# SiLU on ScalarE, convolution taps read from PSUM, paired merge products and new orders in an eight-core delta-rule attention kernel

**Profile.** The page is one execution under the profiler, slowest core; times in us unless marked ns, Lnnn a source line. Parts: engine busy times, 40 slices in busy tenths (PEclk is TensorE's granted clock), DMA queues, the critical chain, the costliest instruction groups (busy, mean ns, idle before and its releaser), DMA issues. The chain is left out here.

```text
span 276.1 us, 4346 instructions; the slowest of 8 cores (269.6 to 276.1 us)
## 1 busy us (share of the span) xinstructions
PE 218.6 (79%) x1413; PEld 160.6 (58%) x1413; DVE 211.5 (77%) x522; ACT 117.1 (42%) x241; POOL 119.5 (43%) x202
## 2 busy tenths in 40 slices
PE   8489755194798078999999887599899969999974
PEld 2265523082566034977876565399585667678952
DVE  2725888989999999879779939977989978646532
ACT  1417982552112256562626781143236363602510
POOL 9050047456068888834788889100101500114010
PEclk9757799579599759999999997689999999999989
DMA  6994030040530011624002002410024300000221
GB/s 144 304 317 146 13 98 0 7 114 1 118 111 2 0 48 28 198 44 110 2 4 77 7 17 59 99 58 0 4 76 131 97 2 2 1 1 2 76 78 38
DMA packets 25107, 18.18 MB, mean 66 GB/s; under 512 B 18876, under 2 KB 20860, under 8 KB 25084
## 3 DMA queue, kind: packets, MB, share of 16 engines
q1 hardware_dynamic: 25084, 17.90, 22.9%
HBM read 15.43 MB, written 2.46 MB: 65 GB/s over the span
## 5 line engine op out<-in xcount | busy, mean ns | idle before, releaser
L963 DVE SCALAR_TENSOR_TENSOR cacc<-xr,cwt,cacc 128x256 f32<-128x256 f32 (+3 forms) x72 | 48.2, 677 | 3.3 <-ACT cacc L788 2.5
L540 PE MATMUL bank<-xnT,wt 128*128 128x259 f32 (+1 forms) x96 | 37.4, 531 | 13.4 <-ACT cacc L788 9.1
L540 PEld LDWEIGHTS bank<-xnT,wt 128*128 128x128 f32 x96 | 19.4, 217 | 24.3 <-issue 18.5
L460 POOL TENSOR_TENSOR QT<-QT,er 128x512 f32<-128x512 f32 x8 | 10.3, 1284 | 25.0 <-PE bank L578 14.4
L347 POOL TENSOR_TENSOR blkt<-xall,c 128x126 f32<-128x126 f32 (+22 forms) x31 | 14.3, 461 | 12.6 <-DMA c<-diag 10.4
L787 ACT COPY xr<-bank 128x259 f32<-128x259 f32 (+1 forms) x24 | 10.7, 444 | 15.6 <-PE bank L540 6.0
L347 POOL TENSOR_TENSOR blkt<-blkU,blkB 128x126 f32<-128x126 f32 (+22 forms) x31 | 14.2, 458 | 6.3 <-DMA blkB<-diag 3.9
L615 PE MATMUL bank<-wot,outs 128*128 128x256 f32 x64 | 16.7, 413 | 0.1
L746 PE MATMUL bank<-ffn_low 128*128 128x256 bf16 x72 | 10.7, 316 | 6.5 <-DVE raws L1160 5.7
L804 ACT ACTIVATE QT<-cacc 128x256 f32<-128x256 f32 x16 | 6.6, 416 | 21.1 <-DVE cacc L963 18.3
L551 PE MATMUL bank<-wg,xnT 128*128 128x512 f32 x32 | 15.1, 599 | 0.2 <-DMA wg<-in_wgate 0.2
(11 more groups left out here) (235 smaller groups left out, 583.9 us busy)
## 6 DMA issues: line engine op xcount, KB each, us to landing
wt<-in_wa SPq DMA_DIRECT2D x4, 512.0 KB, 4.0
wg<-in_wgate SPq DMA_DIRECT2D x4, 512.0 KB, 5.1
wot<-in_wo SPq DMA_DIRECT2D x4, 512.0 KB, 4.1
wt<-in_wa SPq DMA_DIRECT2D x4, 256.0 KB, 4.6
diag<-BP SPq DMA_DIRECT2D x16, 64.0 KB, 2.0
blkB<-diag SPq DMA_DIRECT2D x2, 512.0 KB, 4.7
c<-diag SPq DMA_DIRECT2D x2, 512.0 KB, 4.2
U<-tri_d SPq DMA_DIRECT2D x32, 32.0 KB, 2.1
```

Source lines behind the costliest of these rows:

```text
L460: pool.tensor_tensor(q, q, er[i][:, :], ALU.mult).then_inc(C["qt"].sem(n), 1)
L540: mm = pe.matmul(bank("P", t, n)[:, 0:SEQ - lo], wt[:, t, kk, :], xnT[:, kk, lo:SEQ], start=(kk == 0), stop=(kk == KD - 1))
L963: dve.scalar_tensor_tensor(a, b, cwt[:, n, t, 3 - d:4 - d], a, ALU.mult, ALU.add).then_inc(C["conv"].sem(n), 1)
```

**Timings so far.**

| what | value |
|---|---|
| time, median of 3 runs | 276.34 us (276.3 to 277.17) |
| profiled execution, span of the slowest core | 276.1 us |
| spans of the eight cores | 269.6 to 276.1 us |
| busy: TensorE (PE), VectorE (DVE), ScalarE (ACT), GpSimd (POOL) | 218.6, 211.5, 117.1, 119.5 us |
| mean granted TensorE clock, by core | 0.894 to 0.918 |
| second half of the gate's SiLU on VectorE (L977), 8 | 5.5 us, 682 ns each |
| taps on VectorE (L963), 72 | 48.2 us, 677 ns each |
| far-below test on GpSimd (L504), the two of 128x1408 | 8.2 us, 4121 ns each |
| chain that ended last: PE, DVE, issue, DMA | 20%, 10%, 3%, 3% of the span |

**Reference program.**

```python
# x: (4, 512, 256); H=16 heads, HKV=4, DK=DV=128
xn = layernorm(x)
qkv = silu(causal_dwconv(xn @ qkv_w.T, conv_w))          # 4 taps
q, k, v = split(qkv); q = l2norm(q) * DK**-0.5; k = l2norm(k)
alpha = exp(log_sigmoid(xn @ gk_w.T) / 16); beta = sigmoid(xn @ b_w.T)
def step(S, t):                                            # over 512 tokens
    S = S * alpha[t]
    S = S + k[t] outer ((v[t] - k[t] @ S) * beta[t])
    return S, q[t] @ S
g = (xn @ g_w.T)
o = o * rsqrt(mean(o*o) + eps) * out_norm_w * silu(g)
s = o @ o_w.T
f = ternary(w3) @ (sigmoid(ternary(w1) @ xn) * (ternary(w2) @ xn))
return x + s * silu(f)
```

**Change tried.** SiLU, in the convolution, the gate and the feed-forward gate, was a Tanh on ScalarE and a product on VectorE; it becomes one Silu on ScalarE, and factors of 2 and 4 in later constants go. The copy of each projection to xr goes; the taps read the projection from its PSUM bank, which comes free after the third tap. Lc now puts its products on partitions 64 to 127 of its bank, and the products Lc/Ld, Ld/Le and Le/Lf of different chunks are issued alternately (Mb, Mc, Md), one on each half of the columns. Two of three moves of Ld go from VectorE to ScalarE. The far-below test goes from GpSimd to VectorE. The banks come from a table, which lends the accumulator's bank until the first output projection. The rows of the inverted blocks are laid out otherwise in DRAM, and four DMAs in place of eight bring them back. The orders of all engines are new.

```diff
 ORDER (after: all lists are new; ScalarE's:)
+        XT0.0 Zexp.0 Fsum0.0 P0.0 Zdec0.0 P1.0 H0.0 P2.0 Fsum1.0 H1.0 P3.0 TK.0 H2.0 P4.0 H3.0 P5.0 Fsum2.0 H4.0
+        P0.1 Fsum3.0 E0.0 E1.0 E2.0 E3.0 H5.0 P1.1 Zdec1.0 H0.1 P2.1 TV.0 TK.1 H1.1 P3.1 G0.0 H2.1 QR0.0 QR1.0
+        Fu0.0 E0.1 E1.1 E2.1 E3.1 G1.0 P4.1 TV.1 Fu1.0 Fu2.0 Fu3.0 H3.1 Fu4.0 P5.1 Fu5.0 SQ0.0 H4.1 P0.2 H5.1
+        SQ1.0 H0.2 SQ0.1 TK.2 Lc0.0 P1.2 Lc1.0 Ld0.0 Fd0.0 Fd1.0 P2.2 Le0.0 Lf0.0 H1.2 Le1.0 Rb0.0 Ld1.0 Rd0.0
...
-    P=("raw", lambda j: j + 1), ...
+    P=("conv", lambda j: 3 * j + 3), ...
+PAIRS = dict(Mb=(("Lc", 1), ("Ld", 0)), Mc=(("Ld", 1), ("Le", 0)), Md=(("Le", 1), ("Lf", 0)))
...
-                    sp.dma_start(tri_d, blkU[p]).then_inc(C["tuw"].sem(n), 16)
+                    sp.dma_start(tri_d.rearrange("r p t -> p r t"), blkU[p]).then_inc(C["tuw"].sem(n), 16)
...
-                        for q in range(2):
-                            dst = U[p][32 * b + q:32 * b + 32:2, :]...[:, :, 32 * b:32 * b + 32]
-                            src = tri_d.rearrange("(b u q) r t -> b q r u t", b=4, q=2)[b, q]
-                            sp.dma_start(dst, src).then_inc(C["ur"].sem(n), 16)
+                        dst = U[p][32 * b:32 * b + 32, :]...[:, :, 32 * b:32 * b + 32]
+                        src = tri_d.rearrange("r (q b u) t -> b (r q) u t", b=4, q=2)[b]
+                        sp.dma_start(dst, src).then_inc(C["ur"].sem(n), 16)
...
+                def lc_ld(n, p, _):
+                    lc_ready(n, p, 1)
+                    ld_ready(n, p, 0)
+                    for j in range(8):
+                        upper = lc_unit(n, p, 1, j)
+                        if j == 7:
+                            upper.then_inc(C["x32"].sem(n), 1)
+                        lower = ld_unit(n, p, 0, j)
+                    lower.then_inc(C["z32"].sem(n), 1)
...
-                    act.copy(xr[t % 2][:, 0:w], b[:, 0:w])
                     act.activation(cacc[t % 2][:, 0:w - lo], b[:, lo:w], ACT.Identity,
                                    scale=cwt[:, n, t, 3:4]).then_inc(C["raw"].sem(n), 1)
...
-                    act.activation(silu_at(n, t), src, ACT.Tanh, scale=0.5).then_inc(C["th"].sem(n), 1)
+                    act.activation(silu_at(n, t), src, ACT.Silu).then_inc(C["silu"].sem(n), 1)
...
+                def ld(n, p, c):                                  # ScalarE
+                    wait(act, C["u64"], n, c + 1)
...
+                    act.copy(u[0:32, :, 32:64], z[0:32, :, 0, :])
+                    act.copy(u[64:96, :, 96:128], z[32:64, :, 1, :]).then_inc(C["uc"].sem(n), 1)
...
-                            a, b = cacc[t % 2][:, d:SEQ], xr[t % 2][:, 0:SEQ - d]
+                            a, b = cacc[t % 2][:, d:SEQ], b[:, 0:SEQ - d]       # b is the bank of P
...
-                    dve.scalar_tensor_tensor(dst, dst, 1.0, src, ALU.add, ALU.mult).then_inc(C["silu"].sem(n), 1)
-                    dve.scalar_tensor_tensor(g, g, 1.0, bank("G", i, n)[:, :], ALU.add, ALU.mult)...
...
-                    dve.tensor_copy(u[0:32, :, 32:64], z[0:32, :, 0, :])
                     dve.transpose(t64[32:64, :, 0:32], z[0:32, :, 0, :])
-                    dve.tensor_copy(u[64:96, :, 96:128], z[32:64, :, 1, :])
...
                     for dst, src, l, r, done in ternary_parts(j):
+                        dve.tensor_scalar(l, src, nthr[0:r, j:j + 1], None, ALU.is_lt).then_inc(f_below, 1)
```

More of the change, by code:

```diff
@@ L84 @@
[L84 to L88, removed]
@@ new lines @@
+        XT0.0 XT1.0 Zlin.0 P0.0 Zsum.0 P1.0 P2.0 P3.0 Zrow.0 TK.0 P4.0 P5.0 P0.1 P1.1 GR.0 P2.1 E0.0 Fsum0.0
+        E1.0 E2.0 E3.0 G0.0 TK.1 QR0.0 QR1.0 TV.0 P3.1 E0.1 P4.1 Fu0.0 GR.1 E1.1 G1.0 P5.1 TV.1 P0.2 E2.1 E3.1
+        Fu1.0 Fu2.0 Fu3.0 Fu4.0 Fu5.0 P1.2 QK0.0 SQ0.0 Fd0.0 Fd1.0 SQ1.0 SQ0.1 P2.2 TK.2 Lc0.0 Mb.0 SQ1.1 Mc.0
+        QR0.1 QR1.1 Md.0 GR.2 Rb0.0 QK1.0 Rd0.0 E0.2 E1.2 Ra1.0 Lf1.0 E2.2 Rb1.0 QK0.1 E3.2 Rd1.0 G0.1 P3.2
+        Ra2.0 P4.2 P5.2 Rb2.0 QK1.1 QR0.2 Rc2.0 Rd2.0 Lc0.1 Ra3.0 Mb.1 Rb3.0 Mc.1 Rc3.0 P0.3 Md.1 P1.3 P2.3
@@ new lines @@
+        QR1.2 Rb0.1 G1.1 TK.3 Rd0.1 GR.3 Ra1.1 P3.3 P4.3 SQ0.2 Rb1.1 TV.2 E0.3 E1.3 E2.3 E3.3 Rd1.1 QK0.2 G0.2
+        Ra2.1 Lc0.2 Lf1.1 Mb.2 OT0.0 Rb2.1 Mc.2 OT1.0 Md.2 Rc2.1 Rd2.1 Rb0.2 OUT0.0 Ra3.1 G1.2 Rd0.2 Rb3.1
+        OUT1.0 Ra1.2 TV.3 Rc3.1 Lf1.2 Rb1.2 P5.3 Rd1.2 QR0.3 QK1.2 SQ1.2 QR1.3 Ra2.2 Lc0.3 Mb.3 Rb2.2 Mc.3 Rd2.2
+        Md.3 Rc2.2 Rb0.3 Lf1.3 Rd0.3 Ra3.2 Ra1.3 OT0.1 QK0.3 OT1.1 Rb1.3 Rb3.2 Rd1.3 SQ0.3 SQ1.3 QK1.3 Ra2.3
+        OUT0.1 Rb2.3 Rc3.2 Rd2.3 Rc2.3 G0.3 Ra3.3 OUT1.1 Rb3.3 OT0.2 OT1.2 Rc3.3 OUT0.2 OUT1.2 G1.3 OT0.3 OT1.3
@@ new lines @@
+    dve="""
+        XT1.0 Zlog0.0 Zlog1.0 Ca0.0 Cb0.0 Cc0.0 Zdec0.0 Ca1.0 Cb1.0 Zsplit.0 Cc1.0 Ca2.0 Cb2.0 Cc2.0 Ca3.0 Cb3.0
+        Cc3.0 SK.0 Ca4.0 Cb4.0 Cc4.0 Ca5.0 Cb5.0 GR.0 Cc5.0 Ca0.1 Fth.0 Cb0.1 BB0.0 BB1.0 BB2.0 BB3.0 Ft0.0
+        Cc0.1 Ca1.1 Ft1.0 IV0.0 IV1.0 Cb1.1 IV2.0 Cc1.1 IV3.0 IV4.0 Ca2.1 IV5.0 Cb2.1 IV6.0 SK.1 Cc2.1 Ft2.0
+        IV7.0 IV8.0 GR.1 IV9.0 BB0.1 IV10.0 Ca3.1 IV11.0 Fu0.0 IV12.0 BB1.1 IV13.0 IV14.0 Cb3.1 IV15.0 Cc3.1
+        IV16.0 BB2.1 IV17.0 BB3.1 IV18.0 Fu1.0 IV19.0 Fu2.0 IV20.0 IV21.0 Fu3.0 IV22.0 Fu4.0 IV23.0 IV24.0
+        IV25.0 Fu5.0 IV26.0 IV27.0 IV28.0 IV29.0 IV30.0 Ca4.1 Cb4.1 SQ0.0 Cc4.1 Ca5.1 Cb5.1 QK0.0 Cc5.1 Ca0.2
+        Cb0.2 Cc0.2 Lt.0 SK.2 SQ1.0 SQ0.1 Ld0.0 Ca1.2 Cb1.2 Cc1.2 Ld1.0 Ca2.2 QK1.0 GR.2 Ra1.0 BB0.2 Cb2.2 Cc2.2
+        QK0.1 Rd1.0 BB1.2 BB2.2 BB3.2 Ra2.0 Lt.1 SQ1.1 Rd2.0 Ca3.2 Ra3.0 Cb3.2 Cc3.2 Ld0.1 Ld1.1 Rs2.0 Ca4.2
+        Cb4.2 Cc4.2 Ca5.2 Cb5.2 Cc5.2 Ca0.3 Cb0.3 Cc0.3 Rs3.0 QK1.1 Ca1.3 Cb1.3 Cc1.3 SK.3 Ca2.3 Cb2.3 Ra1.1
+        Cc2.3 GR.3 FN.0 BB0.3 BB1.3 BB2.3 BB3.3 Rd1.1 Lt.2 Ra2.1 SQ0.2 FS0.0 FS1.0 Ld0.2 IV0.3 IV1.3 IV2.3 IV3.3
+        IV4.3 IV5.3 Ld1.2 IV6.3 IV7.3 IV8.3 IV9.3 IV10.3 IV11.3 IV12.3 IV13.3 IV14.3 IV15.3 Rd2.1 IV16.3 IV17.3
+        IV18.3 IV19.3 Ra3.1 IV20.3 IV21.3 IV22.3 IV23.3 IV24.3 IV25.3 IV26.3 IV27.3 IV28.3 IV29.3 IV30.3 Ca3.3
+        Ra1.2 Cb3.3 Cc3.3 Rs2.1 Ca4.3 Cb4.3 Cc4.3 Rs3.1 Rd1.2 Lt.3 FN.1 QK0.2 Ca5.3 Ra2.2 Ld0.3 Ld1.3 Cb5.3
+        QK1.2 Cc5.3 FS0.1 Rd2.2 SQ1.2 FS1.1 Ra1.3 Ra3.2 QK0.3 Rd1.3 Rs2.2 Ra2.3 Rs3.2 FN.2 Rd2.3 FS0.2 SQ0.3
+        Ra3.3 FS1.2 QK1.3 SQ1.3 Rs2.3 Rs3.3 FN.3 FS0.3 FS1.3 END.0""",
@@ L139 @@
 FREED = dict(
-    P=("raw", lambda j: j + 1), G=("gate", lambda j: j + 1), GR=("gr", lambda j: 1), TV=("vn", lambda j: 1),
+    P=("conv", lambda j: 3 * j + 3), G=("gate", lambda j: j + 1), GR=("gr", lambda j: 1), TV=("vn", lambda j: 1),
     TK=("nk", lambda j: 1), E=("e", lambda j: j + 1), SQ=("qs", lambda j: j + 1), QK=("pt", lambda j: j + 1),
-    QR=("eq", lambda j: j + 1), OT=("ot", lambda j: j + 1), Lc=("xe32", lambda j: j + 1), Ld=("u64", lambda j: j + 1),
+    QR=("eq", lambda j: j + 1), OT=("ot", lambda j: j + 1), Lc=("xe32", lambda j: j + 1), Ld=("uc", lambda j: j + 1),
     Le=("xe64", lambda j: j + 1), Lf=("uf", lambda j: j + 1), Ra=("rr", lambda j: j), Rb=("ye", lambda j: j + 1),
@@ L147, with homes @@
 BANKS = 7
-def ring():
-    uses = [(name, j, n, slot) for name, j, n in program("pe") if name in FREED for slot in range(1 + (name == "Fu"))]
-    return uses, {use: at for at, use in enumerate(uses)}
+PAIRS = dict(Mb=(("Lc", 1), ("Ld", 0)), Mc=(("Ld", 1), ("Le", 0)), Md=(("Le", 1), ("Lf", 0)))
+HOME = """
+    010102340105263104357027534630217567102025470245024705643177147650621262762172672172632052545415
+    471275463572505123564540540576753675653035356336563136205366536454316460653260630466261266356622"""
+def homes():
+    uses = [(name, j, n, slot) for stage, k, n in program("pe") for name, j in PAIRS.get(stage, ((stage, k),))
+            if name in FREED for slot in range(1 + (name == "Fu"))]
+    digits = [int(d) for d in "".join(HOME.split())]
+    assert len(digits) == len(uses)
+    home, before, last = {}, {}, {}
+    for use, b in zip(uses, digits):
+        home[use], before[use] = b, last.get(b)
+        last[b] = use
+    return home, before, last.get(BANKS)
 def run(engine, stages):
@@ L221, in attention_kernel @@
         cwt = sb("cwt", [P, NG, 6, 4])
-        xr, cacc = two("xr", SEQ), two("cacc", SEQ)
+        cacc = two("cacc", SEQ)
         er = two("er", CW)
@@ L287, in attention_kernel @@
         s_cum, s_g, s_w, s_rt, s_split = sem("cumsum_ready"), sem("G_steps"), sem("weights_ready"), sem("rows_transposed"), sem("split_steps")
-        s_eg, s_wv, s_rows = sem("decays_ready"), sem("norm_weight_halved"), sem("rows_stored")
+        s_eg, s_rows = sem("decays_ready"), sem("rows_stored")
         f_w, f_sum, f_tot, f_lo = (sem(x) for x in ("ffn_w_loaded", "abs_sums", "abs_totals", "split_low"))
         f_thr, f_below, f_q = (sem(x) for x in ("thresholds_ready", "far_below_marked", "ternary_ready"))
-        f_up, f_th, f_hid, f_dn, f_tg, f_g = (sem(x) for x in (
-            "up_ready", "up_tanh", "hidden_ready", "down_ready", "down_tanh", "ffn_gate_ready"))
+        f_up, f_th, f_hid, f_dn, f_g = (sem(x) for x in (
```

(161 more changed lines are left out.)

77 lines of the change are left out of this document (24 added, 53 removed).

**Estimate beforehand.** No single engine was taken to bound the kernel: VectorE set the early pace, TensorE and VectorE were both nearly full late. 276.3 - 4 - 2 (VectorE) - 5 (pairs) - 2.6 (issues) + 3 (tables) = about 266 us, range 254 to 277.

**Outcome.** New time over old: 1.059, so slower.

| what | before | changed kernel |
|---|---|---|
| time, median (lowest to highest, runs) | 276.32 us (273.37 to 277.17, 4) | 292.21 us (291.81 to 292.64, 4) |
| ratio, 95% interval | | 1.059 (1.053 to 1.065) |
| profiled execution, and the span of its slowest core | span 276.1 us | 291.81 us, span 290.0 us |

A forecast was written before the change was run, and what follows sets the result against it.

The forecast's parts named there:

- The path of the inverted blocks: Last group's chain, placement of the inverses: four fewer DMA issues of about 0.64 us each, 2.6 us off.
- VectorE loses 22 us net: SiLU, gates and Ld moves lose about 26 us, far-below tests add 4 to 5; time gains 4 early, 2 late.
- Table loads: ScalarE changing between Silu, Exp and Tanh: about 17 more loads, 22 us, mostly absorbed; 3 us charged at 20 to 40 us.
- Pairs: Alternated merge products on TensorE, three quarters of about 37 us paired: 5 to 8 us off, 5 us in the sum.
- The way to a slower kernel: Table loads in the chains before the inversions delay each group by four loads: about 281 us; slower had chance 0.14.

**Why the prediction was wrong.**

The forecast was 266 us, and 292.2 were measured. **The main cause is one DMA, the load of the diagonal blocks, whose outermost dimension became 2.** With that load alone cut into two DMAs of 64 rows, and all else as changed, the kernel took 262.95 us, so the load as changed cost 29.3 us. The kernel before with only the new layout of the inverted blocks took 298.5 us with the load as changed and 274.2 us with the load cut in two. In the changed kernel's trace the load moved 512 KB at 50 GB/s with about a tenth of the DMA engines' time busy. From its issue to the first step that uses it, it took 12.5 to 15.3 us in each of the four groups, against 4.9 to 8.4 us with the load cut in two, ahead of the inversion from which the group's merge and recurrence start. These delays added up: the first steps of the four inversions came 9.0, 17.5, 21.4 and 28.6 us later than with the load cut in two, and the end 29.1 us later.

The Trainium skill has this in "DMA: Bandwidth & Descriptors", under why a DMA increments its semaphore by 16: the number of engines is the largest up to 16 that divides the slowest dimension of size above one on both sides, and its rules for kernel authors name "a leading zero-stride broadcast of c copies" as a case. By that rule the old load, 64 rows outermost, gives 16 engines, and the new one gives two, which are 1.3 tenths of 16; the trace, with a DMA share of 0.11 from 192 to 205 us, agrees.

The prediction, point by point:

- *The path of the inverted blocks: four DMA issues fewer, 2.6 us off.* **This is the step that failed.** It counted the issues and left the transfers at their old durations. The load's edit stood in the full diff, but the sum has no term for it; a term that stood at nothing measured 29.3 us. The issues themselves were well judged: the kernel before with the new layout and the load in two DMAs had a ratio of 0.991 (0.988 to 0.995) to the kernel before, 2.4 us, near the 2.6 us. The traces show where it comes from: in the last group the stored inverses had landed at 214.85 us and the placed ones at 222.52 us before, 7.7 us, and at 229.70 and 233.58 us after, 3.9 us.
- *VectorE loses 22 us net, worth 6 us of time.* It lost 35.8 us of busy time. The far-below tests, put at 4 to 5 us, cost 3.4. Two more savings were in no term: the taps cost 8.0 us less (48.2 to 40.2), and the steps of the inversions on VectorE 6.9 us less (38.3 to 31.4). What this was worth in time no run shows by itself.
- *Table loads: 17 more, 22 us of ScalarE, charged 3 us.* There were 13 more, 16.7 us; none of the six Tanh activations needed one, neither the first, which followed an Exp, nor the five after a Silu. The loads cost nothing that could be measured: with Tanh in place of Silu and three loads left, the changed kernel took 293.9 us against 292.2, and with the diagonal load cut in two 263.7 against 263.0. ScalarE is busy for less than half of the span, so they probably fell into its waits; that was not followed up in the trace.
- *Pairs: 5 us, from 5 to 8 us off TensorE if two halves overlap in part.* The halves overlap in full, and the four kinds of products fell from 36.3 to 26.6 us. But with the diagonal load cut in two, issuing the products one after the other took 264.5 us and alternating them 263.0, so in time the pairs are worth between nothing and 3 us.
- *The way to a slower kernel:* four table loads in each group's chain, 281 us. It named the wrong mechanism and was 11 us short; but the delay did arise ahead of each inversion, as it said, in a DMA and not in table loads.

With the load cut in two, the changed kernel is 276.3 x 0.954 = 263.6 us, 12.7 us faster than before, and the forecast's gain was 10.6 us. That the rest came out within 3 us of 266 is in part luck: the tables were charged 3 us too much and the pairs some 2 to 5 us, and the other edits gave more than the 6 us put on VectorE. Of the 12.7 us, the new layout accounts for 2.4 and the pairs for at most 3. The rest belongs to SiLU, taps, moves, banks and new orders together, and no run takes them apart. What sank the forecast was a line of the diff that was not read for cost.

**What to carry to other kernels.**

In every DMA that a diff touches, read the order of the dimensions, not only bytes, packets and the number of DMAs. Outermost belongs a dimension that many DMA engines can share, and a repetition inside it. Here 64 rows outermost with the repetition inside took 4.2 and 4.7 us, and a repetition of 2 outermost 12.5 us or more. Where the layout needs the repetition outside, as here, one DMA for each copy cures it: two DMAs of 64 rows landed after 3.9 and 5.4 us. When all engines do less and the kernel is slower, look at the waits for DMAs, and at whether the DMA engines are busy for only a tenth while the packets are large. Busy time on an engine that is half idle, such as sixteen table loads here, is worth an experiment before it is worth a fear.

**What the runs showed of the hardware that was not expected.**

**Taps from PSUM run undisturbed beside GpSimd.** The middle tap of k and v, by form, before and after:

```profile
L963 DVE SCALAR_TENSOR_TENSOR cacc<-xr,cwt,cacc 128x510 f32<-128x510 f32 x8 | 8.9, 1119 | 0.1
```

```profile
L1021 DVE SCALAR_TENSOR_TENSOR cacc<-bank,cwt,cacc 128x510 f32<-128x510 f32 x8 | 6.0, 746 | 0.2
```

In the kernel before, one of them took 3.58 us while GpSimd ran the two larger far-below tests, 8.2 us in all (start us, us):

```profile
42.99 8.23 POOL L504 TENSOR_SCALAR outs<-raws,nthr 128x1408 bf16<-128x1408 f32 x2 [4.02 <-DVE nthr L1150]
...
47.53 3.58 DVE L963 SCALAR_TENSOR_TENSOR cacc<-xr,cwt,cacc 128x510 f32<-128x510 f32 x1
```

The Trainium skill ("SBUF — State Buffer"), under who interferes with whom, says that a VectorE instruction with two SBUF inputs contends with a GpSimd instruction that reads SBUF, and that one with at most one SBUF input, outside the two-port modes, does not. The traces fit it. Before, cacc and xr were both in SBUF: of the 48 taps of 128x256, the 30 that ran mostly beside a GpSimd instruction took 618 ns in the mean, and the other 18 took 480. With the bank in place of xr, 17 ran mostly beside GpSimd and took 480 ns, the other 31 took 479, and all 72 taps fell from 48.2 to 40.2 us. The far-below test had also left GpSimd, and no run here changed the taps alone; but in the changed kernel the taps beside GpSimd's inversion steps were not slowed either, 478 to 483 ns, where before they took 505 to 609.

**The far-below test is 3.7 times as fast on VectorE:** 1116 ns for 128x1408 against 4121 ns on GpSimd, where it ran beside VectorE's taps.

```profile
L1197 DVE TENSOR_SCALAR outs<-raws,nthr 128x1408 bf16<-128x1408 f32 x2 | 2.2, 1116 | 0.0
```

**Two column halves overlap fully.** In the changed kernel, Ld and Le alternated, at full clock (TensorE's records, start us, us):

```profile
241.40 0.22 PE L655 MATMUL bank<-T,BP 128*64 128x64 f32 x1
241.45 0.22 PE L646 MATMUL bank<-U,X 128*64 128x64 f32 x1
241.46 0.22 PE L655 MATMUL bank<-T,BP 128*64 128x64 f32 x1
241.51 0.22 PE L646 MATMUL bank<-U,X 128*64 128x64 f32 x1
241.52 0.22 PE L655 MATMUL bank<-T,BP 128*64 128x64 f32 x1
```

A pair of records starts about every 0.058 us, and the stage's 32 records last 1.15 us from the first start (241.00) to the last end (242.15). In the kernel before, 16 records of one product lasted just as long:

```profile
228.57 1.15 PE L648 MATMUL bank<-T,BP 128*64 128x64 f32 x16 [0.47 <-DVE U L1044]
```

So the second product costs no time of its own. Why so little of it arrived in the kernel's time wasn't tried; with the diagonal load cut in two, the Lc products still followed 6.6 us of idle time, most of it behind VectorE's transposes and ScalarE's moves:

```profile
L639 PE MATMUL bank<-T,BP 128*64 128x64 f32 x128 | 11.3, 256 | 6.6 <-DVE T L1077 4.1 <-ACT X L902 2.1 <-DVE w L1098 0.3
```

**Transfers beside such a load are slow too.** The 512 KB of wt issued right behind group 1's load of the diagonal blocks landed after 14.2 us, and after 5.1 us with that load cut in two; the 512 KB of wot issued behind group 2's load landed after 15.2 us, and after 7.6 us with that load cut in two.
